# Wider query blocks and a 36-step instruction order in a two-layer graph kernel on one core

### What is the reference?

```
# layer 0
h = max(layernorm(x), 0)
A = adj + I;  d = (A.sum(1) + 1e-8) ** -0.5
x = x + relu((d[:, None] * A * d[None, :]) @ h @ W0)
# layer 1: 128 "heads" d, each with only h = 8 features
h = max(layernorm(x), 0)
q, k, v = (h @ Wq.T).reshape(128, n, 8), (h @ Wk.T)..., (h @ Wv.T)...
a = einsum('dnh,dmh->dnm', q, k) * 128 ** -0.5 + adj + adj
out = einsum('dnm,dmh->dnh', softmax(a, axis=2), v)
x = x + out.reshape(n, 8 * 128) @ Wo.T
```

### What was edited?

- `WB` is 476, `NBL` 7: six blocks of 476 columns and a last one of 472 (`width(n)`). Attention then has 16 x 7 x 26 x 4 = 11,648 steps. All tiles and copies of a block take its width.
- `ORDER` is 36 steps long (`CYCLE`), and holds 41 pairs x, y (`TURN`), 72 scores and 36 halves of values. PE's queue is written as `"".join(ORDER)`, with counters for scores, units and halves. `unit_at(p)` says which unit stands at which step.
- `LEAD` is 264 and `EU` 240: 240 units are done in the first layer, over the same 20 row tiles, 12 in each, spread over the seven places of a tile by `UT`. POOL makes the maximum planes of such a unit in the first four places before it handles q_parts of the tile.
- `adj_tail` goes, with its 26 transfers and waits. The fourth quarter of the maxima's columns is read from adj itself, from column 3,327 - 832 = 2,495 on (`first_key`), so that column 2,495 counts twice in a maximum.
- The loops over k on SP and POOL are written out; all waits are on constants, and the gate semaphore goes.

```diff
-    WB = 416
-    HW = WB // 2
-    NBL = NP // WB
+    WB = 476
+    NBL = (NP + WB - 1) // WB
...
-    LEAD = 184
-    EU = 160
+    LEAD = 264
+    EU = 240
+    UT = (2, 2, 1, 2, 2, 1, 2)
...
-    ORDER = ("xy01v", "0xy1v", "0x1y", "x0y1v", "x01yv", "v0xy1v", "x01y", "0vxy1", "0xy1v", "0xy1V", "0xy1", "0xyV1")
+    ORDER = ("xy01", "v0x1", "yv0x1", "yv0xy1", "vxy01", "xyv01", "xyv01", "xyv0x1", "y0vxy1", "0xy1", "Vxy01", "xy0Vxy1",
+             "xy01", "v0x1", "yv0x1", "yv0xy1", "vxy01", "xyv01", "xyv01", "xyv0x1", "y0vxy1", "0xy1", "Vxy01", "xy0Vxy1",
+             "x01", "yv0xy1", "0v1", "xyx01", "yV0x1", "yv0xy1", "v0x1", "y0xyv1", "0x1", "yv0x1", "yVxy01", "xy0vxy1v")
+    CYCLE = len(ORDER)
+    TURN = sum(step.count("x") for step in ORDER)
...
-    tail_t = dram("adj_tail", (NP, 2 * XC), fp32)
...
+            def first_key(c):
+                return min(c * 2 * XC, N - 2 * XC)
...
-                src = adj_last[:, cols] if 2 * x + t == NT - 1 else adj[rows, cols] if c < 3 else adj_tail[rows, :]
+                src = adj_last[:, cols] if 2 * x + t == NT - 1 else adj[rows, cols]
...
-                    if t < XT or t >= XT + EU // 8:
+                    if t < XT or t >= XT + EU // sum(UT):
                         return []
-                    u = 8 * (t - XT) + g + (g > 3)
-                    return [u, u + 1] if g == 3 else [u]
+                    u = sum(UT) * (t - XT) + sum(UT[:g])
+                    return range(u, u + UT[g])
...
-                                wait(sp, s_tl[i % RB], 16 * (i // RB))
...
-                            act.dma_start(adj_tail[t * P:(t + 1) * P, :], row[s][:, 6 * XC:8 * XC]).then_inc(s_tl[s], 16)
...
+                def width(n):
+                    return min(WB, NP - n % NBL * WB)
...
+                CYCLES = -(-(STEPS + AFTER) // CYCLE)
+                BEGUN = [sum(step.count("x") for step in ORDER[:i]) for i in range(CYCLE)]
+                def unit_at(p):
+                    return LEAD + (p if p < 0 else TURN * (p // CYCLE) + BEGUN[p % CYCLE])
...
-                            nc.scalar.activation(S[j % 3][:, 0:WB], adj_key[j % AK][:], ACT.Copy).then_inc(s_b[j % 3], 1)
+                            nc.scalar.activation(S[j % 3][:, 0:w], adj_key[j % AK][:, 0:w], ACT.Copy).then_inc(s_b[j % 3], 1)
...
-                            cols = slice(0, WB) if dense else slice(HW * h, HW * h + HW)
+                            cols = slice(0, w) if wide == 2 else slice(w // 2 * h, w // 2 * (h + 1))
...
+                        for c in range(CYCLES):
+                            fill, unit, half = 2 * CYCLE * c, LEAD + TURN * c, CYCLE * c - HELD
+                            for letter in "".join(ORDER):
+                                if letter in "01":
+                                    scores(fill)
+                                    fill += 1
+                                elif letter in "xy":
+                                    maximum(pe, unit, 1 if letter == "x" else 0)
+                                    unit += letter == "y"
+                                else:
+                                    wide = 2 if letter == "V" else 1
+                                    values(half, wide)
+                                    half += wide
```

More of the change, by code:

```diff
@@ L241, in sweep, with maximum @@
                     max_turn(dve, xh - 1)
-            def maximum(pe, k, u, rg, end):
-                if u >= end:
+            def maximum(pe, u, rg):
+                if u >= UNITS:
                     return
@@ L481, in _ @@
                             nc.gpsimd.tensor_tensor(rstd[:, e:e + 1], rstd[:, e:e + 1], expo[:, 0:1], ALU.pow).then_inc(s_rs2, 1)
+                            for g in range(4):
+                                for u in units_at(t, g):
+                                    if u % 64 == 1 and u > 64:
+                                        max_planes(pool, u // 64 - 1, (u // 64 - 1) % 2)
                             if e >= 2:
@@ L955, in _ @@
                                 group_values(sp, 0, i // GH, [i % GH])
[L957 to L968 removed]
+                        for p in range(LATE, AFTER + STEPS + 3):
+                            tick(p)
                         for par in range(2):
[L970 removed]
+                            wait(sp, s_os[par], 64 * NG * NBL)
                     @block.gpsimd
@@ L1096, in values @@
                                                         start=first, stop=True, skip_group_check=True)
-                            done.then_inc(s_pv, 2 if dense else 1)
+                            done.then_inc(s_pv, wide)
                         for u in range(EU, LEAD):
-                            maximum(pe, 0, u, 1, END * NG)
-                            maximum(pe, 0, u, 0, END * NG)
-                        def cycle(k, c, end, order):
-                            half = 12 * c - HELD
-                            for i, step in enumerate(order):
-                                p = 12 * c + i
-                                for letter in step:
-                                    if letter in "01":
-                                        scores(k, 2 * p + int(letter), end // 4)
-                                    elif letter in "xy":
-                                        maximum(pe, k, LEAD + p, 1 if letter == "x" else 0, end)
-                                    else:
-                                        wide = 2 if letter == "V" else 1
-                                        if half < end:
-                                            values(k, half, wide)
-                                        half += wide
@@ L1117, in _ @@
-                        for c in range(FIRST // 12):
-                            cycle(0, c, END * NG, ORDER)
-                        def body(k, first, last, end):
-                            for c in range(first // 12, last // 12):
-                                cycle(k, c, end, ORDER)
-                        all_spans(FIRST, FIRST + END + 8, body)
+                            maximum(pe, u, 1)
+                            maximum(pe, u, 0)
+                        for c in range(CYCLES):
[11 more added lines that the diff above has]
+                                    half += wide
```

246 lines of the change are left out of this document (106 added, 140 removed).

### Where does the old version spend its time?

One profiled execution on the slowest core, in us unless ns is written; L12 is line 12 of the kernel. 1 busy time (PEld: TensorE's weight loads), 2 busy tenths in 40 slices (PEclk: granted clock), 3 DMA queues, 4 the chain that ended last, 5 costly groups with the idle time before them and its releaser, 6 DMA issues. The chain is left out here.

```text
span 14250.2 us, 392441 instructions
## 1 busy us (share of the span) xinstructions
PE 13631.5 (96%) x145131; PEld 4628.5 (32%) x145131; DVE 13402.4 (94%) x27589; ACT 13391.9 (94%) x30466; POOL 328.2 (2%) x945
## 2 busy tenths in 40 slices
PE   3889999999999999999999999999999999999999
PEld 2533333333333333333333333333333333333334
DVE  4579999999999999999999999999999999999993
ACT  1269999999999999999999999999999999999997
POOL 1100000000000000000000000000000000000000
PEclk7989999999999999999999999999999999999999
DMA  8975655656565565656556565655656565565653
GB/s 277 261 164 138 145 137 136 145 137 145 137 144 138 135 146 137 144 138 143 138 134 147 137 145 136 146 137 135 145 137 144 137 145 136 137 145 136 145 136 97
DMA packets 2075064, 2081.72 MB, mean 146 GB/s; under 512 B 818905, under 2 KB 1827808, under 8 KB 2066752
## 3 DMA queue, kind: packets, MB, share of 16 engines
q1 hardware_dynamic: 2069118, 2043.41, 59.6%
q10 hardware_dynamic: 4032, 13.31, 0.2%
HBM read 1922.23 MB, written 133.76 MB: 144 GB/s over the span
## 5 line engine op out<-in xcount | busy, mean ns | idle before, releaser
L235 DVE CUSTOM_DVE_ANT_0 swept<-X,adj_row 128x832 f32<-128x832 f32 x13312 | 12987.6, 1022 | 269.3 <-PE X L257 50.8
L1006 ACT ACTIVATE prob<-S 128x416 f32<-128x416 f32 x26624 | 11832.6, 518 | 107.1 <-PE S L1074 37.0
L1074 PE MATMUL S<-q_blk,k_res 52*128 52x416 f16 x26624 | 6860.6, 343 | 32.4 <-ACT S L997 14.4
L1095 PE MATMUL O<-prob,v_pad 128*32 128x208 f32 (+1 forms) x88752 | 6741.5, 385 | 2.5
L257 PE MATMUL X<-mk,mq 40*128 40x416 f16 x26624 | 6392.3, 343 | 248.1 <-DVE m_part L235 225.8
L1074 PEld LDWEIGHTS S<-q_blk,k_res 52*128 52x128 f16 x26624 | 2064.8, 93 | 4543.5 <-ACT S L997 1482.7
L1095 PEld LDWEIGHTS O<-prob,v_pad 128*32 128x32 f32 x88752 | 1860.4, 108 | 2509.3 <-issue 2048.1
L257 PEld LDWEIGHTS X<-mk,mq 40*128 40x128 f16 x26624 | 1471.1, 93 | 2121.5 <-DVE m_part L235 1175.7
L997 ACT ACTIVATE S<-adj_key 128x416 f32<-128x416 f32 x3328 | 1751.6, 526 | 35.0
L235 DVE DVE_READ_ACCUMULATOR2_ANT m_part<- 128x1 f32 x13312 | 1107.6, 83 | 0.0
L207 POOL TENSOR_SCALAR m_neg<-m_full 128x16 f32<-128x16 f32 x208 | 52.8, 254 | 12820.3 <-DVE m_full L218 12820.1
(11 more groups left out here) (86 smaller groups left out, 1043.9 us busy)
## 6 DMA issues: line engine op xcount, KB each, us to landing
adj_key<-adj_by_key SPq DMA_DIRECT2D x3328, 208.0 KB, 3.4
adj_row<-in_adj SPq DMA_DIRECT2D x1200, 416.0 KB, 3.8
mk<-k_planes SPq DMA_DIRECT2D x1664, 104.0 KB
adj_row<-adj_tail SPq DMA_DIRECT2D x400, 416.0 KB, 3.9
mk<-k_planes SPq DMA_DIRECT2D x1664, 52.0 KB
row<-in_adj SPq DMA_DIRECT2D x47, 1663.5 KB, 8.1
adj_by_key<-aT SPq DMA_DIRECT2D x26, 1664.0 KB, 11.7
q_planes<-q_parts SPq DMA_DIRECT2D x26, 1024.0 KB, 14.9
```

What stands on the lines that cost most here:

```text
L235: nc.vector.tensor_tensor_reduce(out=swept[u % 2][:], in0=x_, in1=adj_row[gi % 4][:].rearrange("p (a b) -> p a b", a=2), scale=1.0, scalar ...
L1006: nc.scalar.activation(prob[c % QR][:, d % 4, :], S[b][:, 0:WB], ACT.Exp, scale=2.0).then_inc(s_e[b], 1)
L1074: nc.tensor.matmul(S[b][:, 0:WB], k_res[base:base + KR, d // 2, s * P:(s + 1) * P], q_blk[n % 2][base:base + KR, d // 2, :], start=False, ...
L1095: done = nc.tensor.matmul(O[32 * d:32 * d + 32, cols], v_pad[:, s, 4 * q + d, :], prob[born(j, q) % QR][:, d, cols], start=first, stop=Tru ...
```

### How fast was the old version?

| what | value |
|---|---|
| three runs | 14,249.3, 14,255.7, 14,256.4 us; median 14,255.7 |
| the profiled execution | 14,252.4 us |
| its span, first to last instruction | 14,250.2 us |
| granted TensorE clock, mean of the span | 0.991 of full speed |
| busy PE / DVE / ACT / POOL | 13,631.5 / 13,402.4 / 13,391.9 / 328.2 us |
| first and last exponential | 851.6 and 14,151.2 us from the span's start |
| first and last sweep | 331.9 and 13,963.7 us |
| mean transfer rate | 146 GB/s |

### What happened to the run time?

New time over old: 0.983, so faster.

The changed kernel takes **14,011.3 us** (median of four runs, 14,008.6 to 14,013.5); the kernel before took 14,252.5 in four. The ratio is 0.983, with a 95% interval of 0.981 to 0.985: 241 us or 1.7% faster. The forecast was 13,975 (-282), its range 13,790 to 14,310. The profiled execution took 14,010.8 us; its span is 14,008.8 us, so 241.4 us less than before: 41 us short of the 282 forecast.

What follows compares the result with a forecast made beforehand. No engine was held saturated: PE's fixed order waits alternately, with exponential, score and values making most of the period. Attention -274, copy -32 and first-layer units +24 gave -282 us: 13,975 us, range 13,790 to 14,310.

Steps and rivals of the forecast that it cites:

- The period: Attention: 36 steps of ORDER with maxima take 40.2 us, against 35.91 before; 318.2 such periods.
- The new floors: Attention, least time per 36 steps with blocks of 476: ACT 36.8, DVE 39.1, PE 36.3 us.
- The mean of three excesses: Attention: old time beyond each engine's floor kept; ACT gives 39.9, PE 40.1, DVE 40.7, mean 40.2 us.
- The rival at 40.7: Attention: DVE sets the pace with its old excess, period 40.7 us, 14,130 us in all; chance 0.25.
- A sign of being wrong: Even stretch of attention: X's waits for a sweep grow while ACT shows gaps that scores end.
- Width: Attention, blocks of 476: exponentials, bias copies, scores and values each one eighth fewer instructions with the same elements; difference -274 us.
- Everything scales: Attention: every price and all the excess grow with width; period 41.04, 14,248 us; chance 0.08.
- The looser ring pays: Attention: a faster case with period 39.5 us, 13,750 us in all; chance 0.12.
- The order stalls PE: Attention: a double step's second x waits for a sweep, scores behind it; period 41.7, 14,450 us; chance 0.16.
- The copy: First pass: dropping 26 transfers of adj's last columns, 11.1 MB, saves 32 us; bounds 0 and 50.
- 80 units in the first layer: First layer: 80 more maximum units at 0.30 us each cost 24 us; bounds 0 and 82.
- Straight code on SP and POOL: SP's and POOL's loops written out, register waits and increments gone: counted as nothing, since SP is not late before.

Runs made afterwards that it cites:

- the kernel with 416 columns: Changed kernel with blocks of 416 columns again, new order, lead and first layer kept: 15,295.0 us.
- half sweeps: Each sweep over half of its columns, PE's work unchanged: 13,904.8 us in the changed kernel, 14,142.6 us in the kernel before.
- 36 pairs: Changed kernel with the old twelve steps, one maximum unit per step, 22 of 208 sets left out, first group's maxima for all: 13,689.1 us.
- the run with the five pairs appended: Changed kernel with the old twelve steps three times over, five maximum pairs appended to steps 3, 11, 19, 26 and 33: 14,959.7 us.

### Why was the prediction right, and where it was off?

- **The period**: 40.2 forecast, 40.27 measured; over 318 periods that is 22 of the 41 us missed. The new floors hold: the starts of ACT are 0.05 further apart, values hold PE 0.54 and 0.94, and DVE's 39.1 stood bare in the kernel with 416 columns.
- **The reason given for it** was too even-handed. The mean of three excesses treated the engines alike, and that it came within 0.07 is partly luck. Between DVE and PE the runs single out PE's queue: taking 39% of DVE's busy time is worth 0.2, halving the maximum matmuls another 0.74, halving the values (at full clock) 0.9 with DVE's floor in the way. ACT's share is open, since no run shortens an exponential alone. That DVE "has the least room" is true and not the bound. The rival at 40.7 used an excess that was never DVE's own: half sweeps took only 0.25 of the 35.91 of the kernel before. One count is off: the new order begins two pairs in six of its steps and none in one, where the prediction speaks of five double steps.
- **A sign of being wrong that came half**: X's waits for a sweep grew, 913.5 to 2,288.8 us, but ACT did not starve: scores end only 15.6 us of its idle time in 11,000. The waits alone were no sign of a stall.
- **Width**: the step that fewer instructions carry the fixed part less often stands: +9% for +14% columns without maxima, 578 us at 36 pairs; the five extra pairs in the new order give back more than half.
- **"Everything scales"** fell with the period, 40.27 against 41.04; the starts of ACT alone, 0.44 to 0.45 where scaling gives 0.46, would hardly have told. **"The looser ring pays"** (39.5) is what the width does at 36 pairs, 39.25; the extra pairs take it back.
- **"The order stalls PE"** did not come for this order, and its price was too low: I put 0.3 us on an extra pair, in the old order each costs 0.8, and that kernel is 948 us slower than the changed one.
- **The copy**: 32 forecast, 30.4 measured, 29 the other way round.
- **80 units in the first layer**: this term was mis-sized, +24 forecast, +39 measured, 15 of the 41 us. The step at fault is the constant price, 0.30 us taken from the first eight units of a tile; the next four cost 0.48, and one more at the third place 0.98. The bound of 82 held.
- **Straight code on SP and POOL**, counted as nothing: no idle time from 2,000 to 13,000 us is ended by a DMA after the change, and the stages leave 2.5 us unexplained. It was not taken back by itself.

### What carries over to other kernels?

When three engines look equally busy, price the shortest distance between starts for each, then shorten one engine's work at a time: here 39% of DVE's busy time was worth 0.5% of the period, and the old order in place of the new, with the same instructions, cost 7% of it. Wider tiles pay the fixed part of each instruction less often, but whatever does not widen with them must run more often in the same time, and the hand-written order had to be made anew for that ratio. The price of the first few units placed in a gap was too low for the next ones, and the place of one unit in the gap weighed as much as several more.

### What did the runs show of the hardware?

- **Less work for PE, a lower clock.** With values cut to half, the granted clock fell from 1.00 to 0.50 for stretches of several hundred us; just ahead of one PE had been busy 366.5 of 400 us (91.6%), where the changed kernel has 98.8% and kept its clock in the whole even stretch. The busy share alone does not tell when: from 8,000 to 11,000 us the same run kept 1.00 at 91.5%, and the run with the five pairs appended kept 1.00 at 92.5% from 2,000 to 13,000. What brought the clock down stays open. The cut saved 0.9 us of 40 and the clock took 14.5 (53.9 - 39.4) while it was low. The Trainium skill ("TensorE: Matmul & The Clock Gate", Part 1) says that a gate sets PE's clock by how busy it has been recently; a fall after work was left out fits that, but two stretches with nearly the same busy share kept full clock, so what decided it is not shown here.
- **A shorter sweep is not half as long**: 590 ns on average for 416 columns (half sweeps) against 1,021 for 832 (the changed kernel), both from 2,000 to 13,000 us.
